# Local transformer layers on eight cores: the order of the auxiliary work in a pass, and which engine clips the norms

## The chip, the cores and the metric

The kernel runs on the 8 cores of one Trainium2 chip. Every core does the whole program on its own data; no core waits for another. The time is device microseconds (us) of the slowest core, as the median of several executions. Engines are named as in the profile: PE is TensorE (matmuls and transposes), PEld its weight loads, DVE is VectorE, ACT is ScalarE, POOL is GpSimd, SP is SyncE, which here only issues DMAs.

## The reference, cut to what matters

The program is a stack of eight blocks, each with a residual and a layer norm over 128 features: two attentions with 16 heads, a routed attention, a mixture of experts, a Fourier mixing, a window attention, and two small local transformers. The change touches only those two. Their layer is

```python
h = shift_token(x); q, k, v = split(h @ wqkv)          # heads of 64
q = l2norm(q) * q_scale;  k = l2norm(k) * k_scale       # l2norm: t / max(|t|, 1e-12)
q, k = rotary_xpos(q, k)                                # multiply-adds with tables
o = local_attention(q, k, v)                            # softmax over a window and the one before it
x = x + o @ wo
h = layernorm(shift_token(x)) * g + b                   # eps 1e-5
a, gate = split(h @ w1 + b1)
x = x + (a * gelu(gate)) @ w2 + b2
```

The first one (names `l0f_layers_*`) has 2 layers, 8 heads, a window of 64 and 8 tiles of 128 rows on each core: 16 tile passes. The second (`l3f_layers_*`), the last big phase of the program, has 6 layers, 16 heads, a window of 32 and 4 tiles: 24 tile passes.

## The kernel before

Both are built by `local_transformer_phase` (L929). Its unit is a pass n over one tile of 128 rows (`body(n)`, once on each engine), and every engine has the order of a pass written out by hand. A pass works on three tiles at once: the attention of tile n (scores, softmax, products), the preparation of the tile after it (q, k, v, their norms and rotation), and the rest of the tile before it (output projection, layer norm, gated feed-forward).

The attention of a pass has Q = heads/4 groups of four heads. PE computes scores for eight heads at a time (L1253), DVE adds the mask and finds the row minimum (`lowest`, L1431), ACT takes the exponential (`exp`, L1379), PE transposes (`turn`, L1263), DVE copies the transposed weights out (`copy_turned`, L1440), PE multiplies with v (`product`, L1277), DVE divides (`result`, L1465 and L1467).

Everything else is an *item* of the list `aux` (L959 to L966), a list of G + 1 slots with G = heads/2. `fill` (L1185 to L1233) lets PE write an item into a PSUM bank; `copy_out` on ACT (L1307 to L1338) or `take` on DVE (L1477 to L1517) empties it. Items are placed in turn on four banks (L979 to L984), so an item may be filled only when the item four places before it in the order has been released (`pe.wait_ge(copied[k], before)`). The items, with what happens to them:

- q, k: matmul by wqkv (L1199). ACT copies the bank to `raw` (L1320) and squares it again from the bank into `sq` (L1321); then the bank is released. DVE sums the squares per head (`squares`, L1446), q last, clips the sums of both at 1e-24 (`clip`, L1450), and ACT turns them into 1/norm by Ln and Exp (`norms`, L1363 and L1365). POOL rotates k, then q (`rotate`, L1063 to L1065), adds the halves of k (L1175) and scales k by its norm (L1178). The halves of q are added by DVE (`add_q`, L1455).
- qT, kT: PE transposes the rotated q and k (L1214); ACT copies qT (L1323), DVE copies kT (L1510).
- v: matmul by wqkv (L1199), copied by DVE (L1516).
- oT, wo: transposed output, copied by ACT (L1325), and output projection (L1205), to which DVE adds the residual (L1487). ACT shifts it by a row (`shift_rows`, L1357 and L1358).
- rows: the result turned back to rows (L1217). DVE takes mean and variance (L1489, L1491), ACT makes 1/sqrt by Ln and Exp (`row_norm`, L1370 and L1372), DVE scales (`row_scale`, L1474) and then releases the bank by a drain (L1475).
- norm: the scaled rows turned again (L1220), DVE applies gain and bias (L1497).
- gate, value: matmuls by w1 (L1228). ACT loads the gelu table (L1333), applies gelu (L1335) and loads the table of Ln and Exp again (L1338). DVE forms (value + bias) * gate (L1503).
- down: matmul by w2 (L1232), DVE adds the residual and writes the next layer's input (L1507).

With 16 heads (G = 8) a pass has slots 0 to 8, and the slot of `row_norm`, `row_scale` and `add_q` is in the dictionary `at`. With 8 heads (G = 4) these three stand in the last slot: ACT there does `shift_rows`, `shift_tokens`, the copy of qT, the copy and squares of k, and then `row_norm`; DVE takes value, v, rows, kT and down, and then does `row_scale`, behind which the next pass's `lowest` waits on the same engine. Each engine works strictly in its written order.

Of the kernel before, what the change touches and what calls it, by code (L numbers as in the profile page):

```python
# [928 lines left out]
def local_transformer_phase(nc, S, name, nt, depth, heads, window, wqkv, q_scale, k_scale, wo, w1, w2, vecs, rope, band):  # L929
# [29 lines left out]
    if G == 8:  # L959
        aux = [chunks_of("q"), [("norm", 0)], chunks_of("oT"), [("wo", 0)], [("gate", 0)], [("rows", 0)], [("value", 0)],  # L960
               [("down", 0)] + chunks_of("qT"), chunks_of("v", "kT", "k")]
        at = {"norms": 2, "shift_rows": 4, "row_norm": 5, "row_scale": 7, "q_add": 6}
    else:
        aux = [chunks_of("q"), [("norm", 0)], chunks_of("oT"), [("gate", 0), ("wo", 0)],
               [("value", 0)] + chunks_of("v", "qT") + [("rows", 0)] + chunks_of("kT") + [("down", 0)] + chunks_of("k")]
        at = {"norms": 2, "shift_rows": 4, "row_norm": 4, "row_scale": 4, "q_add": 4}  # L966
# [19 lines left out]
    with ExitStack() as ctx:  # L986
# [24 lines left out]
        log_var, rstd, eps = sb("log_var", [P, 1]), sb("rstd", [P, 1]), sb("eps", [P, 1])  # L1011
# [7 lines left out]
        eps_ready, sq_read, squared, norm_ready = sem("eps_ready"), sem("sq_read"), sem("squared"), sem("norm_ready")  # L1019
# [283 lines left out]
        def _(act):  # L1303
# [3 lines left out]
            def copy_out(n, item):  # L1307
# [6 lines left out]
                if what in ("q", "k"):  # L1314
# [5 lines left out]
                    act.activation(raw[i][:, cols], src, ACT.Copy)  # L1320
                    last = act.activation(sq[:, i, cols], src, ACT.Square)  # L1321
                elif what == "qT":
                    last = act.activation(qT[1 - p][:, 4 * c:4 * c + 4, :], src.rearrange("p (g n) -> p g n", g=4), ACT.Copy)  # L1323
                elif what == "oT":
                    last = act.activation(oT[:, c * BANK:(c + 1) * BANK], src, ACT.Copy)  # L1325
                else:
                    l, t = divmod(m, TILES)
                    if t == 0:
                        act.wait_ge(*loaded(w_ff, l, n_ff))
                    if m:  # L1330

                        act.wait_ge(*is_copied(n - 1, ("value", 0)))
                    act.preload_act_table_set("gelu_and_others")  # L1333
                    for c in range(NH):
                        last = act.activation(gate[0:chunk[c], c, :], src[0:chunk[c], c * P:(c + 1) * P], ACT.Gelu, bias=vec[l % 2][0:chunk[c], NH + c:NH + c + 1])  # L1335
# [4 lines left out]
            def body(n):  # L1340
# [19 lines left out]
                def norms():  # L1360

                    act.wait_ge(squared, n + 2)
                    act.activation(logs[:], ss[:], ACT.Ln)  # L1363
                    act.drain()
                    act.activation(rn[(n + 1) % 2][:], logs[:], ACT.Exp, scale=-0.5).then_inc(norm_ready, 1)  # L1365
# [17 lines left out]
                for g in range(G + 1):  # L1383
# [4 lines left out]
                    if out and g == at["shift_rows"]:  # L1388
                        shift_rows()
                    if g == G and present(n, "k"):  # L1390
                        shift_tokens(n + 2)
                    for it in body_items(n, g):
                        copy_out(n, it)
                    if prep and g == at["norms"]:
                        norms()
                    if out and g == at["row_norm"]:
# [8 lines left out]
        def _(dve):  # L1405
            dve.memset(eps[:], EPS).then_inc(eps_ready, 1)
# [9 lines left out]
            def body(n):  # L1416
# [25 lines left out]
                def squares(i, what):  # L1442
                    wait_copied(dve, n + 1 + behind[what], what)
# [3 lines left out]

                def clip():
                    dve.drain()
                    dve.tensor_scalar(ss[:], ss[:], 1e-24, None, ALU.max).then_inc(squared, 1)  # L1450
# [70 lines left out]
                for g in range(G):  # L1521
# [5 lines left out]
                    if pairs and g % 2 and c:  # L1527
                        result(c - 1)
                    for it in body_items(n, g):
# [3 lines left out]
                    if prep and g == 1:  # L1533
                        squares(0, "q")
                        clip()
                    if prep and g == at["q_add"]:
                        add_q()
                    if out and g == at["row_scale"]:
                        row_scale()
# [846 lines left out]
```

## Time and profile before

| | us |
|---|---|
| median of 3 runs (lowest to highest) | 2548.43 (2548.3 to 2551.72) |
| the profiled execution's own time | 2550.53 |
| its span on the slowest core (core 1) | 2548.7 |
| spans of the eight cores | 2528.3 to 2548.7 |
| granted TensorE clock, mean of a core | 0.900 to 0.908 |

| engine | busy us | share of the span |
|---|---|---|
| PE | 2053.8 | 81% |
| PEld | 1349.1 | 53% |
| DVE | 1716.8 | 67% |
| ACT | 1574.9 | 62% |
| POOL | 783.3 | 31% |

The shares are means over all phases. The 8-head transformer runs from about 382 to 655 us of the span, the 16-head one from about 1917 to 2545 us. The chain of waits that ended last names only the closing norm, because it is followed back only to the last barrier between phases; for the work inside a phase, the windows, the waits and the timelines have to be read.

### The profile page before, as it was taken

Reading aid. Unit: us, or ns where it says so; the run is one execution under the profiler, and the core shown is the slowest. Engines: PE = TensorE matmul, PEld = TensorE weight load, DVE = VectorE, ACT = ScalarE, POOL = GpSimd, SP = SyncE. Lnnn points to the kernel's source line nnn. Section 1 sums busy time; section 2 is a strip of 40 time slices with the busy share of each in tenths; the row PEclk is TensorE's granted clock in tenths of the full one; section 3 lists DMA queues with packets and bytes.
Section 4 is the critical chain, followed back from the end, with each engine's and each line's share of the span. In section 5 each row is a group of like instructions: output and inputs, shape, how many; then the busy total and the mean of one; then the engine's idle time right before and its main releaser. Section 6 shows DMA issues by size and latency. Waiting matters only on the chain. (4 is left out here: it accounts for less than half of the span.)

```text
span 2548.7 us, 50863 instructions; the slowest of 8 cores (2528.3 to 2548.7 us)
## 1 busy us (share of the span) xinstructions
PE 2053.8 (81%) x17812; PEld 1349.1 (53%) x17812; DVE 1716.8 (67%) x4862; ACT 1574.9 (62%) x3456; POOL 783.3 (31%) x800
## 2 busy tenths in 40 slices
PE   5999957887389964876999999969656888888886
PEld 2655544555255542663555555547433565656655
DVE  3999946776389936974777777721235776777775
ACT  2999935776288823644777777723214676766764
POOL 1000006653100001004444444200016675766751
PEclk7999988999699976987999999979857998999998
DMA  3212211000100001347555544010002111111100
GB/s 106 76 59 75 62 36 54 18 18 16 56 19 18 20 8 41 118 131 161 110 111 109 111 106 101 18 67 1 16 27 89 46 31 54 48 37 48 29 21 9
DMA packets 97875, 145.35 MB, mean 57 GB/s; under 512 B 14236, under 2 KB 65224, under 8 KB 96424
## 3 DMA queue, kind: packets, MB, share of 16 engines
q1 hardware_dynamic: 97368, 141.58, 21.4%
q8 instruction: 145, 2.38, 0.4%
q14 instruction: 106, 0.87, 0.1%
q0 software_dynamic: 256, 0.52, 0.1%
HBM read 103.78 MB, written 24.71 MB: 50 GB/s over the span
## 5 line engine op out<-in xcount | busy, mean ns | idle before, releaser
L656 PE MATMUL l2a_att_ps<-l2a_att_kT,l2a_att_qT 128*128 128x512 f32 (+3 forms) x768 | 291.5, 503 | 28.3 <-DVE l2a_att_qT L779 28.3
L796 DVE CUSTOM_DVE_ANT_0 l2a_att_s<-l2a_att_ps,mask 128x128 f32<-128x128 f32 (+7 forms) x256 | 192.6, 753 | 65.5 <-PE l2a_att_ps L660 41.2
L742 ACT ACTIVATE l2a_att_s<-l2a_att_s,l2a_att_least 128x128 f32<-128x128 f32 (+7 forms) x256 | 195.5, 764 | 34.5 <-DVE l2a_att_least L796 34.5
L656 PEld LDWEIGHTS l2a_att_ps<-l2a_att_kT,l2a_att_qT 128*128 128x128 f32 x768 | 130.3, 193 | 115.8 <-issue 107.6
L1199 PE MATMUL l3f_layers_ps<-l3f_layers_wqkv,l3f_layers_hT 128*128 128x512 f32 x288 | 152.8, 657 | 15.6 <-DMA l3f_layers_wqkv<-in_L_ffn_Wqkv 15.6
L796 DVE CUSTOM_DVE_ANT_0 l0a_att_s<-l0a_att_ps,l0a_att_bias 128x1024 f32<-128x1024 f32 x128 | 155.4, 1215 | 11.2 <-DMA l0a_att_bias<-l0a_vec 11.0
L600 POOL TENSOR_TENSOR l2a_att_kT<-l2a_att_k_raw,l2a_att_k_code 128x512 f32<-128x512 f32 x32 | 37.1, 1160 | 403.0 <-PE l2a_att_ps L660 230.9
L742 ACT ACTIVATE l0a_att_s<-l0a_att_s,l0a_att_least 128x1024 f32<-128x1024 f32 x128 | 148.6, 1161 | 17.2 <-DVE l0a_att_least L796 17.1
L820 DVE SCALAR_TENSOR_TENSOR l2a_att_s<-l2a_att_s,l2a_att_factor 128x128 f32<-128x128 f32 (+7 forms) x128 | 114.2, 893 | 58.3 <-ACT l2a_att_s L754 58.3
L674 PEld LDWEIGHTS l0a_att_ps<-ident,l0a_att_s 128*128 128x128 f32 x1024 | 110.9, 141 | 69.9 <-DVE l0a_att_s L817 67.0
L674 PE MATMUL l0a_att_ps<-ident,l0a_att_s 128*128 128x128 f32 x1024 | 140.5, 281 | 9.1 <-DVE l0a_att_s L817 2.6
L748 ACT ACTIVATE l2a_att_pT<-l2a_att_ps 128x512 f32<-128x512 f32 (+1 forms) x192 | 93.2, 486 | 86.5 <-PE l2a_att_ps L674 85.4
L748 ACT ACTIVATE l0a_att_pT<-l0a_att_ps 128x512 f32<-128x512 f32 x256 | 140.2, 604 | 9.1 <-PE l0a_att_ps L674 3.7
L1431 DVE CUSTOM_DVE_ANT_0 l3f_layers_s<-l3f_layers_ps,l3f_layers_mask,l3f_layers_rn 128x128 f32<-128x128 f32 x384 | 107.8, 345 | 46.7 <-issue 45.2
L1379 ACT ACTIVATE l3f_layers_s<-l3f_layers_s,l3f_layers_low 128x128 f32<-128x128 f32 x384 | 117.5, 388 | 24.7 <-DVE l3f_layers_low L1431 24.7
L754 ACT ACTIVATE l2a_att_s<-l2a_att_s,l2a_att_factor 128x128 f32<-128x128 f32 (+7 forms) x128 | 98.6, 770 | 32.5 <-DVE l2a_att_factor L807 29.2
L742 ACT ACTIVATE l1a_att_s<-l1a_att_s,l1a_att_least 128x128 f32<-128x128 f32 (+7 forms) x128 | 99.3, 776 | 27.0 <-DVE l1a_att_least L796 26.1
L674 PE MATMUL l2a_att_ps<-ident,l2a_att_s 128*128 128x128 f32 x576 | 105.1, 293 | 5.3 <-DVE l2a_att_s L820 5.3
L817 DVE TENSOR_SCALAR l0a_att_s<-l0a_att_s,l0a_att_factor 128x1024 f32<-128x1024 f32 x128 | 96.4, 753 | 12.6 <-issue 0.4
L796 DVE CUSTOM_DVE_ANT_0 l1a_att_s<-l1a_att_ps,mask 128x128 f32<-128x128 f32 (+7 forms) x128 | 95.6, 747 | 9.2 <-PE l1a_att_ps L656 9.1
L674 PE MATMUL l1a_att_ps<-ident,l1a_att_s 128*128 128x128 f32 x576 | 89.6, 283 | 13.9 <-DVE l1a_att_s L817 11.7
L748 ACT ACTIVATE l1a_att_pT<-l1a_att_ps 128x128 f32<-128x128 f32 (+2 forms) x192 | 87.3, 489 | 21.8 <-PE l1a_att_ps L674 21.6
(529 smaller groups left out, 5535.0 us busy)
## 6 DMA issues: line engine op xcount, KB each, us to landing
l2a_att_q_raw<-l2a_q SPq DMA_DIRECT2D x32, 512.0 KB
l0a_att_bias<-l0a_vec SPq DMA_DIRECT2D x16, 960.0 KB
l3f_layers_wqkv<-in_L_ffn_Wqkv SPq DMA_DIRECT2D x6, 1536.0 KB, 9.0
l2a_q<-l2a_route_q_stage SPq DMA_DIRECT2D x8, 1024.0 KB, 5.3
l2a_k<-l2a_route_k_stage SPq DMA_DIRECT2D x8, 1024.0 KB, 5.3
l2a_att_k_raw<-l2a_k SPq DMA_DIRECT2D x16, 512.0 KB
l2a_att_k_raw<-l2a_k SPq DMA_DIRECT2D x32, 256.0 KB
l2a_att_k_code<-l2a_code SPq DMA_DIRECT2D x32, 256.0 KB
```

The source lines that it names most:

```text
L600: pool.tensor_tensor(kT[b][:, at], k_raw[:, 0, at], k_code[:, 0, at], ALU.mult)
L656: mm = pe.matmul(banks[:, bank, 0:m], qT[b][:, at:at + P], kT[b][:, j:j + m], start=True, stop=(slots == 1))
L674: mm = pe.transpose(turn_bank(use)[:, j * P:(j + 1) * P], s[:, n % BUFS, 0, kt * P:(kt + 1) * P], S.ident[:])
L742: act.activation(x, x, ACT.Exp, bias=least[:, n % BUFS, slot:slot + 1], scale=-1.0, accum_out=total[:, n % BUFS, slot:slot + 1]).then_inc( ...
L748: act.activation(into, source, ACT.Copy).then_inc(pT_ready[i], 1)
L754: act.activation(x, x, ACT.Copy, scale=factor[:, n % BUFS, 0:1]).then_inc(scaled, 1)
L796: dve.tensor_tensor_reduce(s[:, n % BUFS, part, 0:n_keys], source, add, 1.0, 3.0e38, ALU.add, ALU.min, least[:, n % BUFS, part:part + 1]). ...
L817: dve.tensor_scalar(p[0], p[0], factor[:, at, 0:1], None, ALU.mult).then_inc(combined, 1)
L820: dve.scalar_tensor_tensor(out=p[0], in0=p[1], scalar=factor[:, at, 1:2], in1=p[0], op0=ALU.mult, op1=ALU.add).then_inc(combined, 1)
L1199: mm = pe.matmul(out, hT[m % 2][:], wqkv_sb[l % 2][:, col:col + BANK], start=True, stop=True)
L1379: act.activation(p, p, ACT.Exp, bias=low[:, x // 2 % 2, 4 * (x % 2) + j:4 * (x % 2) + j + 1], scale=-1.0).then_inc(p_ready, 1)
L1431: dve.tensor_tensor_reduce(s[:, x % 2, j, :], ps[:, 2 + j % 2, j // 2 * P:(j // 2 + 1) * P], mask[:, min(n % TILES, 1), :], rn[p][:, 0, h: ...
```

## The change

Five edits, all in `local_transformer_phase`:

1. With 16 heads the slot that held down, qT0, qT1 holds qT0, qT1, down; `add_q` moves from slot 6 to slot 5; `row_scale` moves from slot 7, behind down, to slot 6, ahead of value (on DVE it is now called before the slot's items and no longer after them).
2. ACT no longer squares q and k from the PSUM bank chunk by chunk. It copies each chunk and releases the bank at once, waits for its own copies, and squares the whole row from the copy in SBUF in one instruction.
3. The clip leaves DVE. ACT does Relu(sum - 1e-24) and then Ln(that + 1e-24), with two bias columns.
4. The load of the gelu table stands ahead of the wait for the gate's matmul instead of behind it.
5. With 8 heads `row_norm` on ACT stands ahead of the copy of k instead of behind it.

```diff
     if G == 8:
         aux = [chunks_of("q"), [("norm", 0)], chunks_of("oT"), [("wo", 0)], [("gate", 0)], [("rows", 0)], [("value", 0)],
-               [("down", 0)] + chunks_of("qT"), chunks_of("v", "kT", "k")]
-        at = {"norms": 2, "shift_rows": 4, "row_norm": 5, "row_scale": 7, "q_add": 6}
+               chunks_of("qT") + [("down", 0)], chunks_of("v", "kT", "k")]
+        at = {"norms": 2, "shift_rows": 4, "row_norm": 5, "row_scale": 6, "q_add": 5}
...
-                    act.activation(raw[i][:, cols], src, ACT.Copy)
-                    last = act.activation(sq[:, i, cols], src, ACT.Square)
+                    act.activation(raw[i][:, cols], src, ACT.Copy).then_inc(copied[place[n, item][0]], 1)
+                    if c == NC - 1:
+                        for k, before in sorted(place[n, (what, c)] for c in range(NC)):
+                            act.wait_ge(copied[k], before + 1)
+                        act.activation(sq[:, i, :], raw[i][:], ACT.Square).then_inc(sq_ready[i], 1)
+                    return
...
-                    act.preload_act_table_set("gelu_and_others")
...
-                    act.wait_ge(squared, n + 2)
-                    act.activation(logs[:], ss[:], ACT.Ln)
+                    act.wait_ge(sq_read, 2 * n + 4)
+                    act.activation(logs[:], ss[:], ACT.Relu, bias=clip[:, 0:1])
+                    act.drain()
+                    act.activation(logs[:], logs[:], ACT.Ln, bias=clip[:, 1:2])
                     act.drain()
...
+                    if present(n, "gate") and ("gate", 0) in aux[g]:
+                        act.preload_act_table_set("gelu_and_others")
                     if g == G and present(n, "k"):
                         shift_tokens(n + 2)
-                    for it in body_items(n, g):
-                        copy_out(n, it)
+                    if out and g == at["row_norm"] == G:
+                        for it in body_items(n, g):
+                            if it == ("k", 0):
+                                row_norm()
+                            copy_out(n, it)
+                        if not present(n, "k"):
+                            row_norm()
+                    else:
+                        for it in body_items(n, g):
+                            copy_out(n, it)
...
                 def squares(i, what):
-                    wait_copied(dve, n + 1 + behind[what], what)
+                    dve.wait_ge(sq_ready[i], n + 2)
...
-                def clip():
-                    dve.drain()
-                    dve.tensor_scalar(ss[:], ss[:], 1e-24, None, ALU.max).then_inc(squared, 1)
...
+                    if out and g == at["row_scale"]:
+                        row_scale()
                     for it in body_items(n, g):
                         take(it)
                     if prep and g == 0:
                         squares(1, "k")
                     if prep and g == 1:
                         squares(0, "q")
-                        clip()
                     if prep and g == at["q_add"]:
                         add_q()
-                    if out and g == at["row_scale"]:
-                        row_scale()
```

## Rows read from the trace of the kernel before

**Rows 1.** Windows: us, busy PE, PEld, DVE, ACT, POOL, PEclk, DMA; first 14, 21 passes.

```profile
403.40:615.10 211.70, 168.87 (x1604) 119.88 (x1606) 148.22 (x505) 148.85 (x365) 118.86 (x133) 0.93 0.09 19
1973.70:2487.40 513.70, 438.97 (x4514) 310.90 (x4513) 384.68 (x1278) 344.33 (x856) 335.34 (x346) 0.96 0.14 39
2220.90:2247.60 26.70, 23.62 (x226) 16.41 (x223) 18.57 (x62) 16.52 (x41) 15.70 (x17) 0.87 0.08 20
2392.70:2415.90 23.20, 19.58 (x215) 13.87 (x213) 17.85 (x62) 16.58 (x42) 14.27 (x15) 1.00 0.08 18
2415.90:2439.80 23.90, 20.55 (x228) 14.89 (x223) 18.55 (x62) 16.56 (x41) 15.68 (x17) 1.00 0.08 18
```

**Rows 2.** Waits, 400 to 650 us: who waited for whom, total us, times, longest.

```profile
DVE l0f_layers_hn L1474 <- ACT l0f_layers_rstd L1372: 28.8, 13, 2.2
...
PE l0f_layers_ps L1199 <- DVEq L1475: 14.7, 12, 1.2
...
ACT L1333 <- PE l0f_layers_ps L1228: 9.0, 7, 3.1
```

**Rows 3.** Timeline, ACT, one 8-head pass: start us, us, line, operation, idle before and releaser.

```profile
512.51 0.31 ACT L1358 ACTIVATE l0f_layers_fT<-l0f_layers_xm 64x128 f32<-64x128 f32 x1
...
513.49 0.60 ACT L1323 ACTIVATE l0f_layers_qT<-l0f_layers_ps 128x512 f32<-128x512 f32 x1
515.30 0.60 ACT L1320 ACTIVATE l0f_layers_k_raw<-l0f_layers_ps 128x512 f32<-128x512 f32 x1 [1.22 <-PE l0f_layers_ps L1199]
...
516.41 0.29 ACT L1370 ACTIVATE l0f_layers_log_var<-l0f_layers_mv,l0f_layers_eps 128x1 f32<-128x1 f32 x1
...
518.20 2.44 ACT L1379 ACTIVATE l0f_layers_s<-l0f_layers_s,l0f_layers_low 128x128 f32<-128x128 f32 x8 [1.22 <-DVE l0f_layers_low L1431]
```

**Rows 4.** Timeline, DVE, the same 8-head pass.

```profile
513.66 0.18 DVE L1491 BATCH_NORM_AGGREGATE l0f_layers_mv<-l0f_layers_stats 128x2 f32<-128x6 f32 x1
...
514.42 0.35 DVE L1507 SCALAR_TENSOR_TENSOR xT<-l0f_layers_ps,l0f_layers_vec,l0f_layers_xm 128x128 f32<-128x128 f32 x1
517.01 0.41 DVE L1474 TENSOR_SCALAR l0f_layers_hn<-l0f_layers_ps,l0f_layers_mv,l0f_layers_rstd 128x128 f32<-128x128 f32 x1 [2.24 <-ACT l0f_layers_rstd L1372]
517.81 0.35 DVE L1431 CUSTOM_DVE_ANT_0 l0f_layers_s<-l0f_layers_ps,l0f_layers_mask,l0f_layers_rn 128x128 f32<-128x128 f32 x1 [0.39 <-issue]
```

**Rows 5.** Timeline, PE, the same 8-head pass: the scores.

```profile
515.20 1.10 PE L1253 MATMUL l0f_layers_ps<-l0f_layers_kT,l0f_layers_qT 64*64 64x128 f32 x32
```

**Rows 6.** The clip by its source line: duration ns min/median/max, first and last start.

```profile
L1450 DVE TENSOR_SCALAR l3f_layers_ss<-l3f_layers_ss x24: 181/796/809, 1926.6 to 2486.6; 128x32 f32<-128x32 f32 x24
```

**Rows 7.** Page, costliest groups: an ACT operation on 1024 elements.

```profile
L742 ACT ACTIVATE l0a_att_s<-l0a_att_s,l0a_att_least 128x1024 f32<-128x1024 f32 x128 | 148.6, 1161 | 17.2 <-DVE l0a_att_least L796 17.1
```

**Rows 8.** Timeline, POOL and DVE at the same moment, before the first 16-head pass.

```profile
1931.79 2.35 POOL L1175 TENSOR_TENSOR l3f_layers_k_rot<-l3f_layers_k_rot,l3f_layers_k_tmp 128x1024 f32<-128x1024 f32 x1
...
1931.87 3.35 DVE L1455 TENSOR_TENSOR l3f_layers_q_rot<-l3f_layers_q_rot,l3f_layers_q_tmp 128x1024 f32<-128x1024 f32 x1 [5.09 <-POOL l3f_layers_q_tmp L1065]
```

**Rows 9.** Timeline of one 16-head pass at full clock: DVE, ACT, POOL, PE.

```profile
2320.48 0.34 DVE L1431 CUSTOM_DVE_ANT_0 l3f_layers_s<-l3f_layers_ps,l3f_layers_mask,l3f_layers_rn 128x128 f32<-128x128 f32 x1
...
2325.15 0.18 DVE L1491 BATCH_NORM_AGGREGATE l3f_layers_mv<-l3f_layers_stats 128x2 f32<-128x6 f32 x1
...
2326.50 0.86 DVE L1503 SCALAR_TENSOR_TENSOR l3f_layers_u<-l3f_layers_ps,l3f_layers_vec,l3f_layers_gate 128x128 f32<-128x128 f32 x3
...
2328.04 0.20 ACT L1372 ACTIVATE l3f_layers_rstd<-l3f_layers_log_var 128x1 f32<-128x1 f32 x1
...
2323.14 2.36 POOL L1175 TENSOR_TENSOR l3f_layers_k_rot<-l3f_layers_k_rot,l3f_layers_k_tmp 128x1024 f32<-128x1024 f32 x1
2325.65 1.90 POOL L1178 TENSOR_TENSOR l3f_layers_k_rot<-l3f_layers_k_rot,l3f_layers_rn 128x1024 f32<-128x1024 f32 x1
...
2327.51 0.91 PE L1232 MATMUL l3f_layers_ps<-l3f_layers_u,l3f_layers_w 128*128 128x128 f32 x6 [1.08 <-DVE l3f_layers_u L1503]
...
2331.10 1.98 PE L1199 MATMUL l3f_layers_ps<-l3f_layers_wqkv,l3f_layers_hT 128*128 128x512 f32 x4
```

More of the change, by code:

```diff
@@ L1010, in local_transformer_phase @@
         stats, mv = sb("stats", [P, 6]), sb("mv", [P, 2])
-        log_var, rstd, eps = sb("log_var", [P, 1]), sb("rstd", [P, 1]), sb("eps", [P, 1])
+        log_var, rstd, eps, clip = sb("log_var", [P, 1]), sb("rstd", [P, 1]), sb("eps", [P, 1]), sb("clip", [P, 2])
         gate, u = sb("gate", [P, NH, P]), sb("u", [P, NH, P])
@@ L1018, in local_transformer_phase @@
         vm_ready = [sem("vm_ready0"), sem("vm_ready1")]
-        eps_ready, sq_read, squared, norm_ready = sem("eps_ready"), sem("sq_read"), sem("squared"), sem("norm_ready")
+        sq_ready = [sem("q_sq_ready"), sem("k_sq_ready")]
+        eps_ready, sq_read, norm_ready = sem("eps_ready"), sem("sq_read"), sem("norm_ready")
         q_started, k_started, q_rotated, k_rotated = (sem(n) for n in ("q_started", "k_started", "q_rotated", "k_rotated"))
@@ L1389, in body @@
                         shift_rows()
+                    if present(n, "gate") and ("gate", 0) in aux[g]:
+                        act.preload_act_table_set("gelu_and_others")
                     if g == G and present(n, "k"):
                         shift_tokens(n + 2)
-                    for it in body_items(n, g):
-                        copy_out(n, it)
+                    if out and g == at["row_norm"] == G:
[8 more added lines that the diff above has]
+                            copy_out(n, it)
                     if prep and g == at["norms"]:
                         norms()
-                    if out and g == at["row_norm"]:
+                    if out and g == at["row_norm"] < G:
                         row_norm()
@@ L1405, in _ @@
         def _(dve):
-            dve.memset(eps[:], EPS).then_inc(eps_ready, 1)
+            dve.memset(clip[:, 0:1], -1e-24)
+            dve.memset(clip[:, 1:2], 1e-24)
+            dve.memset(eps[:], EPS)
+            dve.drain().then_inc(eps_ready, 1)
             dve.wait_ge(zeroed, 1)
```

## The prediction

> **What bounds the kernel now.** The page comes first, and it says little: no engine is above 81%, and its chain of waits ends in the closing norm. So I read the windows. The edits lie in two phases only, and 14 passes of the 8-head phase take 211.7 us (15.1 each), 21 passes of the 16-head phase 513.7 us (24.5 each) [rows 1]. No engine is full in either: in a 15.1 us pass PE, the fullest, is busy 12.1. Each pass is a ring of waits that goes through all engines, and what a pass costs is the length of that ring. The waits say where, and timelines of single passes give the order in it.
>
> In the 8-head phase the last wait of the ring is on DVE: `row_scale` sits idle 28.8 us in 13 passes until ACT has the layer norm's 1/sqrt [rows 2]. Its data are there far earlier. The variance is ready at 513.84, and ACT has free time from 514.09, when qT is copied; but in its written order k's copy and squares come first, and they wait for PE until 515.30, so `row_norm` starts at 516.41 [rows 3, 4]. DVE had ended `down` at 514.77 and scales at 517.01. Behind it on DVE stands the next pass's first `lowest` (517.81), whose scores PE had finished at 516.30 [rows 4, 5], and on PE the matmul of q waits for the same bank (14.7 us in 12 passes, [rows 2]). ACT's next exponential, 518.20, waits for `lowest` [rows 3].
>
> In the 16-head phase the ring has two halves, which I measure from v's matmul (call it v) and from the second `lowest` of a pass (call it A). In the pass of [rows 9] A is 2320.48, the 1/sqrt is done at 2328.24 (A + 7.76) behind exponentials, gelu and two table loads, and the next v starts at 2331.10 (A + 10.62). The clip lies in the other half, v to A: it takes 0.18 us in some passes and 0.80 in most [rows 6], and a pass at full clock is 23.2 or 23.9 us accordingly [rows 1]; 5 of 20 passes are of the short kind, which gives 23.7. The mean is 24.5, since in the same windows, of which three stand in [rows 1], 10 of the 20 passes have a granted clock below 1: at 0.87 a pass is 26.7.
>
> **Edit 5, `row_norm` ahead of k, 8 heads.** No instruction is added. ACT can start it at 514.1 and has it in 0.6 (516.41 to 517.01, [rows 3, 4]), so by 514.7; DVE comes free at 514.77 and scales until 515.2. k's copy is not pushed: it waits for PE until 515.30 anyway. If a variance came late, k would wait behind it; here it is 0.25 ahead. What is late next is the scores, ready at 516.30, so `lowest` starts near 516.45 instead of 517.81: 1.36 us a pass, passed on whole to the exponential. 13 passes give 17.7 us. From below: PE now stands in the path, and in about half of the passes part of the stretch may run at the lower clock (0.93 on the mean, [rows 1]); if that returns 0.6 us in each, 10 us are left. From above: the whole idle time, 28.8 us. I take 17.
>
> **Edit 4, gelu table.** 9.0 us of ACT's idle time stand before the load, one of 3.1 in the tail of the phase [rows 2]. The load then runs in that time; what follows it on ACT is the path to the shifted rows. The six others total 5.9; I count 5, between 0 and 9. In the 16-head phase nothing waits there.
>
> **Edit 2, squares from SBUF.** It adds a wait of ACT on its own copy, and queued behind it are the exponentials (after k) and the copies of oT (after q). One instruction on 1024 elements replaces two of about 0.6. The nearest row is 1.16 [rows 7], which has a bias and an accumulator; two pipelined squares cost 1.0 to 1.2. With the self-wait of 0.1 to 0.3 the squares are ready 0.1 to 0.4 us later; I take 0.25, and for k it is nearly covered, since the exponential waits for `lowest` anyway. q's lies on the path (sum of squares, A) in each 16-head pass. With it comes a gain: banks are free half a microsecond earlier, but PE in front of oT is not on the ring, so nothing.
>
> **Edit 3, clip to ACT.** DVE loses 0.18 or 0.80 and a drain of about 0.1: in 16-head passes -0.3 or -0.9 on the path to A. ACT gains a Relu and a drain: its small operations take 0.20 to 0.29 [rows 3, 9], so +0.3 to +0.4, and the first exponential of A, which follows, starts up to 0.1 later; bounds 0 and +0.4. Together with edit 2, A comes at v + 12.7 in every pass: like the short passes of today, 0.6 better than the long ones. In the 8-head phase the clip goes as the Relu comes, zero.
>
> The 0.80 is a wait for POOL. [Rows 8] show it best: POOL runs 1931.79 to 1934.14, DVE's `add_q`, which reads two tensors in SBUF, started at 1931.87 and ended at 1935.22, that is 1.08 after POOL's end. The Trainium skill (SBUF — State Buffer, section Who interferes with whom) says the same of both kinds, a one-source operation in its two-port mode and one with two SBUF inputs: who comes first holds the shared port for its whole instruction. Against the move itself speaks the Trainium skill (ScalarE: Activation LUTs, Rules for kernel authors), which puts max and relu on VectorE; by that rule edit 3 would lose its 0.3 us and gain nothing, about 6 us slower over the 16-head phase. The trace decides otherwise here, since 0.80 on DVE stand against 0.3 on ACT.
>
> **Edit 1, the new order with 16 heads.** What matters is when u, the gated product, is done. Today it is at A + 6.9 (2326.50 + 0.86); then down (0.91), `add_q`, qT and, last, qT1, which waits for the bank of `rows`. After the edit `row_scale` is ahead of u on DVE, and its 1/sqrt comes only at A + 7.76, or A + 7.9 with the Relu. So: `row_scale` ends at A + 8.35 (0.4 and a drain), u at A + 9.2, down from A + 9.35 to 10.25, product 0.55, next v at A + 10.8. The row of today is 10.62. DVE's stall is thus paid for by qT, which is now ready long before. Cost 0.2.
>
> `add_q` moves to A + 4.85, where the mean and variance are ready (2325.33), and there POOL is at work: its addition ends at A + 5.02 (2325.50), its scaling runs from A + 5.17 to 7.07 [rows 9]. DVE waiting at the first should get the port at its end, as in [rows 8], and end at A + 6.1: hidden, since `row_scale` waits until 7.9. In passes where POOL starts earlier (the first of each layer, which has no look-back copy ahead of it and so follows k's copy directly, now 0.5 earlier), it comes behind the scaling: `add_q` to A + 7.7, copy of the third transposed group (0.7), `row_scale` 8.8, v at A + 11.2. So 12.7 + 10.8 = 23.5 in three of four passes and 24.0 in one: mean 23.6 against 23.7 today. 21 passes: -2. If DVE always came second, 24.0 against 23.7 gives +6.
>
> PE's idle time changes shape: today 1.1 before down, 0.4 and 0.5 before qT; afterwards over 2 us in one piece before down. In the pass of [rows 1] at 0.87 the clock fell to its lower level just behind these gaps. All falls together cost (24.5 - 23.7) x 21 = 16 us today. Without a reason for the sign I count +4 and keep 16 either way.
>
> **Sum**, on the profiled execution (span 2548.7, own time 2550.5, 2.1 above the median of 2548.4): -17 - 5 - 2 + 4 = -20, or 2530.5; on the median 2528.4. I state 2530 for the median, a little toward the bounds of the slow side.
>
> **Rivals.**
> - A, slower: the clock. Long idle in front of down in every 16-head pass drops PE to 1.2 GHz behind it. At 26.7 a pass, the level of the 0.87 row, 21 passes cost (26.7 - 24.5) x 21 = +46, against -22 in the 8-head phase: +24, 2572; it decides once the mean 16-head pass is above 25.5. For it: the gap grows and half of the passes have a fall already. Against: PE's total idle time grows by half a microsecond only, and each fall lengthens its pass, so that the next gap meets another moment. Chance 0.13.
> - B, the 8-head gain shrinks to 8, because PE at a lower clock or POOL's chain takes the place of the removed wait, 2540. For: PE is then last to be ready. Against: POOL's scaled k has over 1 us in hand. 0.12.
> - C, the clock stays full in the 16-head phase: -16 more, 2512. 0.15.
> - D, `add_q` is second to POOL everywhere: +6 and not -2, 2537. 0.15.
> - E, `row_norm` turns out not to be what DVE waits for: 2548. For it nothing in the rows. 0.03.
>
> My forecast has 0.42. Its own range is 2522 to 2538. The range for 8 in 10 takes in C, D, B and half of A: 2511 to 2552. About 0.2% (5 us) is what a measurement tells from none. Faster holds nearly all of the forecast, C, and most of B and D: 0.73; same 0.14; slower, most of A: 0.13.
>
> **What would show it.** 8 heads: DVE's wait for the 1/sqrt gone, windows of a pass near 13.5 us, and `lowest` right behind the scores. ACT's load of the gelu table without idle time. 16 heads: no clip, squares of about 1.1, DVE idle 1 us or more before `row_scale`, PE idle about 2 us before down and little before qT, `add_q` 1.2 to 2.6 long; a pass at full clock 23.5 to 24.0. The forecast is wrong if the 16-head phase moves by more than 10 us either way, or if the 8-head phase gives back less than 12.

## The result, and the profile after

The changed kernel takes 2546.36 us (median of 20 runs, 2537.04 to 2682.34) against 2553.01 for the kernel before in the same series (2546.87 to 2704.08); the ratio is 0.996, with an interval of 0.9946 to 0.9975. It is faster, by 0.4% or some 10 us. Some executions of either kernel have a lower TensorE clock on part of the cores and take up to 6% longer, and the ratios compare the others alone. The forecast was 20 us (2530). The sign held and the time is inside the wide range of 2511 to 2552, but outside the forecast's own range of 2522 to 2538: half of the gain is missing.

The comparison that says most is the length of each phase, taken on every core from the first to the last exponential that makes the norms' reciprocal roots (L1365 before, L1371 after: one in each pass, so these lengths hold 15 passes of the 8-head phase and 23 of the 16-head phase):

| us | 8 heads | 16 heads |
|---|---|---|
| before | 225.1 to 227.6, mean 226.4 | 552.1 to 562.5, mean 556.3 |
| after | 200.8 to 202.5 on six cores, 211.5 and 210.1 on cores 2 and 3 | 564.1 to 572.0, mean 568.4 |

The 8-head phase gave back about 22 us on the mean of all cores, and the 16-head phase took 12 of them. Both parts belong to the prediction: the first it has at 22, the second at +2.

**8 heads.** The largest wait of [rows 2], DVE's for the 1/sqrt, is no longer in the list of waits of that stretch. What is there on `lowest` is the wait for the scores, and on ACT's exponential the one for `lowest` (this view's columns: engine, tile and line, what it waited for, total us, times, longest):

```profile
DVE l0f_layers_s L1450 <- PE l0f_layers_ps L1254: 28.4, 16, 3.1
...
ACT l0f_layers_s L1385 <- DVE l0f_layers_low L1450: 10.9, 16, 2.2
```

Timelines of one pass of core 2, ACT and DVE (start us, us, line, operation, idle time before and releaser), which answer to [rows 3, 4]:

```profile
518.60 1.28 ACT L1397 ACT_TABLE_LOAD   x1
...
524.01 0.29 ACT L1376 ACTIVATE l0f_layers_log_var<-l0f_layers_mv,l0f_layers_eps 128x1 f32<-128x1 f32 x1
524.37 0.20 ACT L1378 ACTIVATE l0f_layers_rstd<-l0f_layers_log_var 128x1 f32<-128x1 f32 x1
525.60 0.60 ACT L1321 ACTIVATE l0f_layers_k_raw<-l0f_layers_ps 128x512 f32<-128x512 f32 x1 [1.02 <-PE l0f_layers_ps L1200]
...
524.82 0.40 DVE L1489 TENSOR_SCALAR l0f_layers_hn<-l0f_layers_ps,l0f_layers_mv,l0f_layers_rstd 128x128 f32<-128x128 f32 x1
526.99 0.35 DVE L1450 CUSTOM_DVE_ANT_0 l0f_layers_s<-l0f_layers_ps,l0f_layers_mask,l0f_layers_rn 128x128 f32<-128x128 f32 x1 [1.77 <-PE l0f_layers_ps L1254]
```

`row_norm` now runs in the time in which ACT would have waited for k anyway, the row scaling starts with no idle time in front, and `lowest` waits for PE. That is the order predicted. The 1.77 us in front of `lowest` is longer than foreseen, because this core's TensorE was granted 0.80 of its clock in the phase. The first window is that of core 2, the slowest core, the second that of core 4 (us, busy time and instructions of PE, PEld, DVE, ACT, POOL, granted clock, DMA share, GB/s):

```profile
390.00:600.00 210.00, 186.72 (x1650) 132.09 (x1651) 148.56 (x510) 162.94 (x393) 126.23 (x144) 0.80 0.12 28
...
410.00:585.00 175.00, 148.75 (x1517) 104.06 (x1515) 141.42 (x464) 150.93 (x359) 109.44 (x124) 1.00 0.10 22
```

**16 heads.** One pass of core 2 at full clock, on DVE, POOL and PE, the answer to [rows 9]. A is 2253.69:

```profile
2253.69 0.34 DVE L1450 CUSTOM_DVE_ANT_0 l3f_layers_s<-l3f_layers_ps,l3f_layers_mask,l3f_layers_rn 128x128 f32<-128x128 f32 x1
...
2258.47 1.19 DVE L1470 TENSOR_TENSOR l3f_layers_q_rot<-l3f_layers_q_rot,l3f_layers_q_tmp 128x1024 f32<-128x1024 f32 x1
...
2261.49 0.41 DVE L1489 TENSOR_SCALAR l3f_layers_hn<-l3f_layers_ps,l3f_layers_mv,l3f_layers_rstd 128x128 f32<-128x128 f32 x1 [1.24 <-ACT l3f_layers_rstd L1378]
2262.18 0.86 DVE L1518 SCALAR_TENSOR_TENSOR l3f_layers_u<-l3f_layers_ps,l3f_layers_vec,l3f_layers_gate 128x128 f32<-128x128 f32 x3 [0.28 <-issue]
...
2258.56 2.86 POOL L1179 TENSOR_TENSOR l3f_layers_k_rot<-l3f_layers_k_rot,l3f_layers_rn 128x1024 f32<-128x1024 f32 x1
...
2263.19 0.91 PE L1233 MATMUL l3f_layers_ps<-l3f_layers_u,l3f_layers_w 128*128 128x128 f32 x6 [2.32 <-DVE l3f_layers_u L1518]
...
2264.64 1.55 PE L1200 MATMUL l3f_layers_ps<-l3f_layers_wqkv,l3f_layers_hT 128*128 128x512 f32 x3
```

`add_q` starts 0.09 us before POOL's scaling and lasts 1.19; POOL's instruction, which is 1.90 before [rows 9], lasts 2.86. DVE idles for the 1/sqrt, u comes at A + 8.49 to 9.35, down at A + 9.50, v at A + 10.95 (predicted 10.8), and PE idles 2.32 us before down. A pass at full clock is 23.5 us, as worked out. But few passes are at full clock: 3 to 9 of the 23 on each core, where before it was 12 to 17. The same core's windows, each one pass:

```profile
2153.84:2178.92 25.08, 21.32 (x218) 15.53 (x217) 17.72 (x63) 16.93 (x41) 19.02 (x22) 0.93 0.15 39
2178.92:2202.45 23.53, 19.77 (x218) 14.41 (x217) 17.72 (x63) 16.93 (x40) 15.92 (x16) 1.00 0.25 87
2202.45:2228.92 26.47, 22.72 (x218) 16.04 (x217) 17.73 (x63) 16.93 (x41) 16.01 (x16) 0.87 0.07 18
2228.92:2253.99 25.07, 21.32 (x218) 15.53 (x217) 17.71 (x63) 16.93 (x40) 15.99 (x16) 0.93 0.14 38
2253.99:2277.51 23.52, 19.77 (x218) 14.42 (x217) 17.72 (x63) 16.93 (x40) 19.01 (x22) 1.00 0.16 41
```

DVE and ACT do the same work to 0.02 us in all five; only PE's busy time and the clock differ. On core 2 the three kinds repeat in turn, mean 25.0; over the whole phase and all cores the mean is 24.7 (568.4/23), as the first passes are shorter. Inside the pass at 0.87 the clock falls to its lower level at the end of the gap, and down takes 1.62 us where it took 0.91; first PE's timeline, then windows:

```profile
2211.65 1.62 PE L1233 MATMUL l3f_layers_ps<-l3f_layers_u,l3f_layers_w 128*128 128x128 f32 x6 [2.32 <-DVE l3f_layers_u L1518]
...
2202.45:2209.00 6.55, 5.62 (x70) 5.03 (x69) 5.97 (x26) 6.28 (x16) 6.41 (x5) 1.00 0.01 5
2209.00:2213.20 4.20, 1.88 (x10) 1.45 (x7) 1.79 (x6) 1.81 (x5) 0.88 (x1) 0.74 0.02 4
2213.20:2216.00 2.80, 2.80 (x19) 1.78 (x19) 0.96 (x3) 0.62 (x2) 0.00 (x0) 0.50 0.00 0
```

0.50 is 1.2 GHz. v's four matmuls behind it then take 3.75 us instead of 1.98 [rows 9].

### The profile page after: what moved, and what is told of

Read it like the earlier page. It is cut to its first block and busy times, and to the rows that moved or that the text cites. A ratio compares the mean times of both kernels' runs of the same rounds, so it can differ in the third digit from the quotient of the medians.

```text
span 2545.2 us, 50844 instructions; the slowest of 8 cores (2524.8 to 2545.2 us)
## 1 busy us (share of the span) xinstructions
PE 2082.9 (82%) x17812; PEld 1385.1 (54%) x17812; DVE 1696.0 (67%) x4826; ACT 1596.1 (63%) x3448; POOL 795.6 (31%) x800
## 5 line engine op out<-in xcount | busy, mean ns | idle before, releaser
L1200 PE MATMUL l3f_layers_ps<-l3f_layers_wqkv,l3f_layers_hT 128*128 128x512 f32 x288 | 162.2, 692 | 14.1 <-DMA l3f_layers_wqkv<-in_L_ffn_Wqkv 14.1
L674 PEld LDWEIGHTS l0a_att_ps<-ident,l0a_att_s 128*128 128x128 f32 x1024 | 123.5, 148 | 55.1 <-DVE l0a_att_s L817 40.4
L674 PE MATMUL l0a_att_ps<-ident,l0a_att_s 128*128 128x128 f32 x1024 | 147.1, 291 | 6.3 <-DVE l0a_att_s L817 2.6
L1321 ACT ACTIVATE l3f_layers_k_raw<-l3f_layers_ps 128x512 f32<-128x512 f32 x48 | 28.7, 597 | 117.1 <-PE l3f_layers_ps L1200 117.1
```

Of the source, the lines that this page charges most:

```text
L674: mm = pe.transpose(turn_bank(use)[:, j * P:(j + 1) * P], s[:, n % BUFS, 0, kt * P:(kt + 1) * P], S.ident[:])
L1200: mm = pe.matmul(out, hT[m % 2][:], wqkv_sb[l % 2][:, col:col + BANK], start=True, stop=True)
```

## The experiments

Phase lengths are ranges over the cores, in us. Ratios are to the kernel before, timed on the same chip.

**1. The order of the 16-head passes undone in the kernel after (e1_order_back).** The theory was that the clock behind the new gap eats the gain; the rival, that the new order or the moved add itself lengthens the path.

```
-               chunks_of("qT") + [("down", 0)], chunks_of("v", "kT", "k")]
-        at = {... "row_scale": 6, "q_add": 5}
+               [("down", 0)] + chunks_of("qT"), chunks_of("v", "kT", "k")]
+        at = {... "row_scale": 7, "q_add": 6}
```

> The changed kernel with edit 1 undone: 16 heads again in the order down, qT0, qT1, with add_q in slot 6 and row_scale in slot 7. Theory (clock): the 16-head phase, 568 us from first to last norm after the change against 556 before, lost 12 us because the gap of 2.3 us before down lets PE's clock fall in two of three passes. With the order back the clip is still gone from VectorE, so a pass at full clock is near 23.3 us and falls are no more frequent than before: 16-head phase 545 to 555 us, the whole 15 to 25 us under the changed kernel, ratio to before about 0.988. Rival 1 (edits 2 and 3 cost the 12 us, through ScalarE's longer chain): the 16-head phase stays near 568, ratio 0.996. Rival 2 (falls depend on how a pass's length meets the clock, not on the gap): mean pass 24.5 to 25.1, ratio 0.990 to 0.996.

Ratio 0.9839 (0.9812 to 0.9866), 2515.04 us. 16 heads: 546.2 to 548.7 on six cores, as expected of the theory, 569.5 and 571.8 on cores 0 and 1, which nothing foresaw; 8 heads about 202, and 210 on cores 2 and 3. So without edit 1 the change is worth 1.6%: the 12 us that the 16-head phase lost, and more, were edit 1's. The two slower cores are not explained by gaps in the pass: apart from single falls to 0.50 their granted clock stays at one figure, 0.81 (windows of 1.5 us on core 0 read it one after another, also where TensorE is busy for all of them), and the others have 0.97 on the mean. Windows of the whole stretch, cores 0, 1, 2, 3:

```profile
2000.00:2400.00 400.00, 374.93 (x3422) 271.39 (x3422) 282.29 (x960) 272.33 (x638) 254.34 (x262) 0.80 0.14 39
2000.00:2400.00 400.00, 374.47 (x3440) 269.68 (x3440) 280.88 (x948) 272.05 (x633) 253.92 (x263) 0.81 0.15 40
2000.00:2400.00 400.00, 347.71 (x3658) 249.50 (x3656) 296.96 (x1006) 286.07 (x671) 268.22 (x275) 0.97 0.15 43
2000.00:2400.00 400.00, 349.64 (x3619) 249.59 (x3619) 294.94 (x1006) 284.68 (x671) 267.71 (x277) 0.96 0.16 45
```

**2. The order alone, in the kernel before (e2_order_only).** The same lines changed the other way.

> The kernel before with edit 1 alone (16 heads: qT0, qT1, down; add_q in slot 5, row_scale in slot 6 ahead of value). Theory (clock): 8-head phase unchanged at 226 us; 16-head phase longer, as clip stays on VectorE (0.6 us a pass more than in the changed kernel) and the clock falls behind the gap: 570 to 585 us against 556, ratio 1.006 to 1.011. Rival (the order costs only its 0.2 us of path, the clock is no matter of the gap): 560 us, ratio 1.001 to 1.002.

Ratio 1.0165 (1.0127 to 1.0203), 2592.79 us; 16 heads 574.3 to 586.5, mean 577.8, which is 21 us more than before; 8 heads unchanged (225.2 to 227.3). The phase is as expected, the ratio above the 1.006 to 1.011 expected; the slowest core has the longest phase, 586.5. Alone, edit 1 is a loss, and the clock is not all of it: on core 4 the passes at full clock take 24.33 us on the mean against 23.68 before, which makes 15 of the 21 us over 23 passes. The order on the shared port goes with it, as the add is long (2.7 us) in 19 of its 24 instances on that core, and short in 21 before: here POOL's scaling starts first and `add_q` ends 1.08 us after its end, and in PE's new order down stands behind qT, which waits for that add. Core 4, DVE, POOL, PE:

```profile
2246.77 2.71 DVE L1455 TENSOR_TENSOR l3f_layers_q_rot<-l3f_layers_q_rot,l3f_layers_q_tmp 128x1024 f32<-128x1024 f32 x1
...
2246.50 1.90 POOL L1178 TENSOR_TENSOR l3f_layers_k_rot<-l3f_layers_k_rot,l3f_layers_rn 128x1024 f32<-128x1024 f32 x1
...
2249.63 1.06 PE L1214 MATMUL l3f_layers_ps<-ident,l3f_layers_q_rot 128*128 128x128 f32 x8 [1.76 <-DVE l3f_layers_q_rot L1455]
2251.69 0.91 PE L1232 MATMUL l3f_layers_ps<-l3f_layers_u,l3f_layers_w 128*128 128x128 f32 x6 [1.00 <-DVE l3f_layers_u L1503]
```

**3. `row_norm` ahead of k alone, in the kernel before (e3_row_norm_only).** Only the branch of the diff that calls `row_norm` ahead of `copy_out` of k.

> The kernel before with edit 5 alone (8 heads: row_norm ahead of k's copy on ScalarE). Theory: this wait alone makes nearly all of the gain of the 8-head phase: from 226 to 205 to 209 us (17 to 21 us), 16-head phase unchanged, ratio 0.992 to 0.994. Rival (the early table load, the early release of the banks by edit 2 and the shorter stay of the clip share it): 212 to 218 us, ratio 0.995 to 0.997.

Ratio 0.9923 (0.9893 to 0.9953), 2541.73 us; 8 heads 202.5 to 208.1, mean 204.9, so 21.5 us less; 16 heads 550.6 to 560.4, as before. Nearly the whole 8-head gain is this edit. An ordinary pass takes 13.53 us here and 13.52 in the kernel after; the remaining 3 us or so to the 202 of the kernel after lie in a few passes, mostly the first, and experiment 8 bears on them. Part of the wait in front of the gelu table has gone too, without edit 4. Before it was 9.0 us in 7 waits [rows 2]; on the same core 1 it is now

```profile
ACT L1333 <- PE l0f_layers_ps L1228: 5.9, 3, 3.3
```

**4. Twelve transposes of the identity ahead of down, in the kernel after (e4_filler).** They are added work for TensorE, whose output is overwritten.

```
                     for it in body_items(n, g):
+                        if G == 8 and pairs and it[0] == "down":
+                            for _ in range(12):
+                                pe.transpose(ps[:, 2, 0:P], S.ident[:], S.ident[:])
                         fill(n, it)
```

> The changed kernel with 12 extra transposes of the identity (about 1.6 us of PE time) put before down in each 16-head pass, into a bank that nobody reads; they fill most of the 2.3 us gap and wait for nothing. Theory (clock): the granted clock of the 16-head phase goes from 0.93 to 0.98 or more and a pass from 25.0 to about 23.6 us: 16-head phase about 540 us, ratio to before 0.984 to 0.989. Rival (the clock does not follow this gap): clock 0.93, pass 25.0 us or more, ratio 0.996 or higher. If TensorE's extra work makes the whole die slower (a clock of 0.81 as in the 8-head phase of two cores), the pass is 24 to 25 us with no fall.

Ratio 0.9825 (0.9797 to 0.9854), 2519.36 us; 16 heads 535.4 to 539.2; on core 4 the clock is 1.00 and the pass 23.53 from the fourth pass on. The filler's 1.47 us leave 1.01 of idle time before down. Core 4, PE timeline and window:

```profile
2232.32 1.47 PE L1290 MATMUL l3f_layers_ps<-ident 128*128 128x128 f32 x12
2234.80 0.91 PE L1234 MATMUL l3f_layers_ps<-l3f_layers_u,l3f_layers_w 128*128 128x128 f32 x6 [1.01 <-DVE l3f_layers_u L1522]
...
2000.00:2400.00 400.00, 358.35 (x3878) 267.23 (x3877) 301.51 (x1020) 287.94 (x680) 283.72 (x279) 1.00 0.15 41
```

A pass at full clock is as long as before the filler (23.53), so the path is untouched, and 568.4 became 538: the falls of the clock cost 30 us in the kernel after. This shows the cause by itself.

**5. The kernel after once more (c_after)**, as a control on another chip.

> The changed kernel itself once more, on the chip of the next three, as their measure: ratio to before 0.994 to 0.998, 8-head phase 201 to 212 us, 16-head phase about 568 us.

Ratio 0.998 (0.995 to 1.001), 2542.43 us against 2555.15, an interval that takes in 1, so that this series shows no gain; 8 heads 200.8 to 202.8 on all cores, 16 heads 564.1 to 570.4, mean 566.8. Here no core is at 0.81 in the 8-head phase, yet the 16-head phase is as slow: the loss there does not hang on the pair of cores.

**6. The rotated q's halves on both sides of down (e5_split_qt)**, to share out the gap without added work; the row scaling stands behind u again.

```
-               chunks_of("qT") + [("down", 0)], ...
+               [("qT", 0), ("down", 0), ("qT", 1)], ...
-                    if out and g == at["row_scale"]:
-                        row_scale()
                     for it in body_items(n, g):
                         take(it)
                     ...
+                    if out and g == at["row_scale"]:
+                        row_scale()
```

> The changed kernel with the slot ordered qT0, down, qT1 and row_scale behind value (slot 6, after the items) instead of ahead of it. Down then waits for the gated product and for the gate's bank only; only qT1 waits for the bank of rows. By the rows of the changed kernel (gelu ends at A + 5.9, u takes 0.9, down 0.9, row_scale ends at A + 8.3, qT1 0.6, product 0.5) v starts at A + 9.8 instead of A + 10.95: a pass at full clock 22.4 us. Theory (clock): no gap above 0.6 us before down, few falls: mean pass 22.4 to 23.2, 16-head phase 510 to 535 us against 568, ratio to before 0.973 to 0.983. Rival (another engine or the q and k rotation on GpSimd takes over at once): mean pass above 24, ratio above 0.988.

Ratio 0.978 (0.9713 to 0.9846), 2511.5 us; 16 heads 513.9 to 517.3 on six cores (passes of 22.44), 551.3 and 549.2 on cores 2 and 3, whose clock was at 0.81 from about 2140 or 2155 us on. The expected pass of 22.4 came. u no longer waits for the 1/sqrt. Core 4, DVE, POOL and PE:

```profile
2254.33 1.19 DVE L1470 TENSOR_TENSOR l3f_layers_q_rot<-l3f_layers_q_rot,l3f_layers_q_tmp 128x1024 f32<-128x1024 f32 x1
...
2254.37 2.92 POOL L1179 TENSOR_TENSOR l3f_layers_k_rot<-l3f_layers_k_rot,l3f_layers_rn 128x1024 f32<-128x1024 f32 x1
...
2257.05 0.91 PE L1233 MATMUL l3f_layers_ps<-l3f_layers_u,l3f_layers_w 128*128 128x128 f32 x6 [0.74 <-DVE l3f_layers_u L1518]
```

**7. The rows copied to SBUF, so that their bank is free before the scaling (e6_rows_copied)**; the scaling reads the copy, behind u.

```
                         dve.bn_stats(stats[:], src[:, 0:P])
+                        if G == 8:
+                            dve.tensor_copy(hr[:], src[:, 0:P]).then_inc(copied[...], 1)
...
```

> The changed kernel with the rows copied out of their bank at once (one more VectorE copy of 128x128, about 0.3 us) and row_scale, reading the copy, behind value; order qT0, qT1, down. No item of the last slot waits for row_scale any more. Theory: down starts once the gated product is done, A + 6.9, v at A + 8.6: a pass near 21.5 us if nothing else takes over, bounded by VectorE (busy 17.7) and TensorE (busy 19.8 of it), 16-head phase 490 to 520 us, ratio to before 0.965 to 0.978. Rival (TensorE is so full that the die's clock goes to 0.81 as in the 8-head phase, or GpSimd's chain is the bound): mean pass 22.5 to 23.5, ratio 0.978 to 0.985.

Ratio 0.9897 (0.9859 to 0.9935), 2526.63 us; 16 heads 546.1 to 549.7, where 490 to 520 was expected and 0.978 to 0.985 of the rival; neither came. It falls some 30 us behind experiment 6, and the trace of core 4 says where:

```profile
2249.02 0.27 DVE L1509 COPY l3f_layers_hr<-l3f_layers_ps 128x128 f32<-128x128 f32 x1
2249.49 2.86 DVE L1471 TENSOR_TENSOR l3f_layers_q_rot<-l3f_layers_q_rot,l3f_layers_q_tmp 128x1024 f32<-128x1024 f32 x1
...
2249.36 1.90 POOL L1180 TENSOR_TENSOR l3f_layers_k_rot<-l3f_layers_k_rot,l3f_layers_rn 128x1024 f32<-128x1024 f32 x1
...
2252.49 1.07 PE L1216 MATMUL l3f_layers_ps<-ident,l3f_layers_q_rot 128*128 128x128 f32 x8 [2.13 <-DVE l3f_layers_q_rot L1471]
```

A copy of 0.27 us ahead of the add moved its start from just before to 0.13 behind POOL's, and the add then took 2.86 instead of 1.19. All but one or two of the 24 adds of each core are as slow here, within 0.1 us but for the first.

**8. The clip back on VectorE, in the kernel after (e7_clip_back).** Edit 3 undone: `tensor_scalar(ss, ss, 1e-24, None, ALU.max)` on DVE, ACT takes the logarithm at once.

> The changed kernel with edit 3 undone: clip on VectorE, no Relu. Theory: VectorE waits 0.2 to 0.8 us for GpSimd's port in each 16-head pass, so a pass at full clock is 23.8 to 24.4 instead of 23.5; the 16-head phase 572 to 585 us, 0.2% to 0.6% above the changed kernel. Rival (the Relu on ScalarE costs as much as the clip did): equal to the changed kernel within 0.1%.

Ratio 1.0069 (1.0042 to 1.0096), 2566.69 us; 8 heads 204.8 to 207.4, mean 205.9, 16 heads 563.9 to 592.1, mean 573.9. Against the kernel after in the same series (0.998, experiment 5) edit 3 is worth 0.9% beside the new order, more than the 0.2% to 0.6% expected. In the phases it is 7 us of 16 heads and 4 us of 8 heads on the mean; the rest of the 24 us is at least in part that of single cores (592.1 on core 6), and passes of over 30 us occur (30.52 on core 4, 32.06 on core 2) that no run explains. In the 16-head passes the same race is at work: `add_q` starts at 2257.17 on core 4, POOL's scaling at 2256.87 for 1.90, and the add ends 2.68 later, at 2259.85, 1.08 after POOL. Such a pass takes 24.07 instead of 23.53 at full clock, which would be 12 us over the phase; fewer passes below full clock (8 to 12 on seven cores instead of 14 to 17) give some of it back.

**9. The copy behind the add (e8_copy_after_add)**: experiment 7 with the copy below `add_q()`, and a drain behind it that releases the bank.

> The kernel after, with the rows of the 16-head passes copied to SBUF by VectorE behind the add of the rotated q (in e6_rows_copied the copy stood ahead of that add), and with the row scaling behind the gated product. If what held e6 back was the add of q falling behind POOL's scaling (it ended at 2252.34 on core 4, 1.08 us after that scaling's end, and TensorE then idled 2.13 us for the rotated q), the add ends again about 1.2 us after the start of the scaling, that idle time goes, and the 16-head phase comes to 500 to 535 us (e6: 546 to 550), ratio 0.97 to 0.985. If instead the copy on VectorE and its place in the row are what costs, the phase stays at 545 us or over and the ratio at 0.988 to 0.992.

Ratio 0.9714 (0.9679 to 0.975), 2484.42 us, the fastest of all medians; 16 heads 511.9 to 517.7 at a clock of 1.00. `add_q` (2263.01) is ahead of POOL (2263.06) again and lasts 1.19, and PE's idle time before qT is 0.25. But for that drain, the same instructions as in experiment 7 in another order: 32 us less.

**10. Experiments 6 and 9 together (e10_copy_split).**

> e8_copy_after_add with the rotated q's two halves turned ahead of and behind the down projection, as in e5_split_qt. If the rows bank's release still sets v in e5 (phase 514 to 517 us, passes 22.44), the copy gives v and the next scores an earlier start and the phase comes to 490 to 512 us, ratio 0.965 to 0.975. If something else ends last in e5's pass, the two are the same: 514 to 517 us and 0.975 to 0.982.

Ratio 0.9733 (0.9692 to 0.9773), 2490.74 us; 16 heads 520.5 to 526.2. Neither expectation was met: it is some 8 us longer in the phase than either part. Core 4's passes tell most of it. An ordinary one takes 22.43 us, as in experiment 6 (22.44), so beside the split the copy adds nothing. Two passes have the add second to POOL's scaling (2.67 and 2.93 us long) and take 26.70 and 25.73; experiment 9 has the same two, at 24.49 and 23.74, and experiment 6 has none on this core behind the phase's first two. PE's idle time before down, for u, has grown to 22.0 us in 18 passes from 14.1 in experiment 9 and 13.4 in experiment 6. Why u is later, and why the two passes cost more here, stays open.

**11. Experiment 6 again (e11_split_again).**

> e5_split_qt once more, on the chip of this call: the order of the 16-head passes is first half of the rotated q, down, second half, and the row scaling stands behind the gated product. Expected as there: 16-head phase 514 to 517 us on cores at a clock of 1.00 and 550 on a pair that runs at 0.86, 8-head phase 201 to 205, ratio 0.972 to 0.985.

Ratio 0.9723 (0.9689 to 0.9757), 2486.65 us. The two versions, splitting qT or copying the rows behind the add, can't be told apart (0.9723 and 0.9714). In the profiled execution the 16-head phase is 514.0 to 517.7 on cores 2, 3, 6 and 7, as expected, and 575.0 to 578.7 on cores 0, 1, 4 and 5, whose clock was near 0.80.

**12. Eight transposes ahead of down, in the kernel before (e9_before_filler).** As experiment 4, with 8.

> The kernel before, with 8 transposes of the identity ahead of the down projection in each 16-head pass (work added for TensorE, its output overwritten). Theory: the kernel before itself loses time to the clock there (passes of 26.70 us at 0.87 between passes of 23.20 and 23.90); with the 1.08 us of idle time ahead of down filled the clock stays at 1.00, all passes take 23.2 to 23.9, and the 16-head phase goes from 556 to 535 to 550 us, ratio 0.991 to 0.998. Rival: the clock's falls in the kernel before come from the other gaps of the pass; then the phase stays at 553 to 562 us and the ratio at 0.999 to 1.003.

Ratio 0.9964 (0.9943 to 0.9985), 2548.17 us. On cores 4 to 7 the clock in 2000 to 2400 us is 1.00 and the phase 542.7 to 546.5, mean 544.0 where it was 555.4: 11 us came back. On cores 0 to 3 the mean clock is 0.93 to 0.95 and the phase 552.9 to 557.0, but not by falls behind gaps. All four cores sit at 0.81 until some time between 2110 and 2154 us, and at 1.00 from there. Core 2:

```profile
2000.00:2100.00 100.00, 95.82 (x881) 70.37 (x879) 71.43 (x243) 66.17 (x163) 63.30 (x66) 0.81 0.16 44
2160.00:2400.00 240.00, 213.39 (x2260) 153.71 (x2260) 185.52 (x615) 166.45 (x412) 162.56 (x169) 1.00 0.16 43
```

From 1990 to 2480 us no core falls to 0.50, so the filler took away every fall of the kernel before as well.

## Why the prediction was wrong, point by point

**Edit 5, right.** Foreseen -17; alone it gave -21.5. Per pass the size was right, 1.36 us against 1.43; the forecast counted 13 passes, the phase's length holds 15. `lowest` starts right behind the scores, the idle time before the scaling is gone, and k's copy waits for PE behind `row_norm`. The price from below, PE in the path at a lower clock, did not come: the phase's clock went from 0.95 to 1.00 on core 4, in experiment 3 too. With denser passes TensorE no longer falls there.

**Edits 2, 3 and 4 in the 8-head phase: partly luck.** Foreseen were -5 for edit 4 and zero for the clip; all of them together gave about -3. The table load has no idle time in front (518.60), but edit 5 alone had already ended four of the seven waits (9.0 us before, 5.9 in experiment 3), and in an ordinary pass nothing was left for the others to gain (13.53 and 13.52). The clip's zero was wrong the other way: with it back on DVE the phase is 4 us longer (experiment 8), so edits 2 and 4 gave nothing that shows. That the 8-head sum of -22 was met owes something to these errors, which cancel.

**Edits 2 and 3 in the 16-head phase, direction right.** The square of 1024 elements is 1.06 us, for which 1.16 was the nearest row, and two of 0.6 went. Without edit 1 (experiment 1) six cores run 547.6 us on the mean, 9 below before. The sum has 0.4 us a pass for edits 2 and 3, which is 9 us over 23 passes. At full clock an ordinary pass is 23.07 on core 4, 0.6 below the 23.68 before, and more falls take a part of that back. What the sum left out is that the clip's place also decides who comes first at the port: with edit 1, the clip on DVE or on ACT makes 0.9% (experiment 8).

**Edit 1, the path at full clock: right.** v at A + 10.95 against 10.8, DVE idle 1.24, PE idle 2.32 before down, `add_q` 1.19, passes of 23.5. The 24.0 foreseen for one pass in four did not come: on six cores 22 or 23 of the 24 adds are short. Rival D, the add second everywhere, did not come in the kernel after, but it is real: it is what experiments 2, 7 and 8 show, and on cores 0 and 1 of the kernel after the add was second too in the stretches in which their clock was 0.81 (2.06 us long, POOL's scaling started 0.9 earlier). Its price of 24.0 us a pass was near: 24.07 in experiment 8. As to when the add is first, the prediction put its port grant at POOL's previous end. In the passes read, the add takes 1.19 us when it starts 0.03 to 0.10 us ahead of POOL's scaling, so the kernel after is close to the edge.

**The clock: the step that failed.** It says "PE's idle time changes shape" and "Without a reason for the sign I count +4 and keep 16 either way". There was a reason for a sign: three short gaps became one of 2.32 us, and with it the mean clock is below full in 14 to 18 of 23 passes on each core, where before it was in 6 to 11. (The prediction read core 1, which had the most.) The falls cost 30 us in the kernel after (experiment 4). Before they cost 12 on the mean of the cores (556.3 against 544, which is 23 passes of 23.67, the mean of those at full clock; experiment 12 bears it out), where the prediction had 16. So the term that stands at +4 measured +18. At full clock the phase went from 544 to 538, -6 where -2 stood. Together that is the +12 of the 16-head phase, forecast as +2. Both bounds that were set for being wrong speak here: the 16-head phase moved by more than 10 us, while the 8-head phase gave more than 12.

**Rival A** had the mechanism, with a chance of 0.13, and the place, but too high a price: it took every pass at 26.7 us. The mean is 25.0 on core 2, as the falls come in turns of 1.5, 3 and none, and 24.7 over the phase, below the 25.5 from which it would have been slower. The argument against it, that total idle time grows little, was the wrong measure: experiment 4 added 1.47 us of work in one place, and from the fourth pass on all falls went.

## What to carry to other kernels

Moving work so that several short waits of TensorE become one long one can cost more than the wait: count each gap, and what the clock does behind it, not their sum. An instruction with two SBUF inputs on VectorE next to one on GpSimd is a race, and a neighbour of 0.27 us may decide 1.7; look at both starts before an edit and place what can't be hidden ahead, as experiment 9 did. When several edits are made together, price each with and without the others: edit 1 lost 1.6% alone and about 1.2% with all the others in place (0.996 against 0.9839), and edit 3 saved 0.9% beside it.

## What the runs showed of the hardware

Beside full and half clock, the granted clock has a third level in these traces, 0.81. It held a pair of cores of one die through a phase while its other two cores had 1.00 or 0.97: cores 2 and 3 with 8 heads in the kernel after (phase 211 instead of 202 us), cores 0 and 1 with 16 heads in experiment 1 (571 instead of 548). In experiment 12 it held all four cores of a die, from between 1952 and 1994 to between 2110 and 2154 us, and then let go inside the same phase. The profiled executions that show it are all of changed kernels, but that denser passes bring it is not shown. The Trainium skill (TensorE: Matmul & The Clock Gate, section Seeing it yourself, the note on the peak-current limiter) tells of 13/16 of the clock for a whole die once three of its cores run dense matmuls; the figure agrees, and the whole die does in experiment 12 but not for the pairs. Whether it is that limiter no run shows, and the same kernel had no such pair on another chip (experiment 5). It goes with an uncertainty of some 25 us in the medians of one of the densest versions: 2511.5 in experiment 6 and 2486.65 in its repetition.

That the add on DVE ends 1.08 us after POOL's instruction [rows 8] held in experiments 2, 7 and 8 (1.08, 1.09, 1.08). The other side was new: when DVE is first, POOL's 1.90 us grow to 2.86, by 0.96, and the passes are the shorter ones all the same (23.53 against 24.07 with the add second, experiment 8). The order on the port is therefore not a matter of total work but of which of the two engines can wait.
